# Gate logits of one image from one two-block product, a wait left out, and layer norms moved to GpSimd

## The chip, the cores and the metric

The kernel runs on the 8 cores of one Trainium2 chip, each core working on its own 2 of the 16 images; the cores do not talk to each other. The metric is device microseconds of the slowest core. In the text PE is TensorE, ACT is ScalarE, DVE is VectorE, POOL is GpSimd. Line numbers (L806) are those of the kernel before, unless the kernel after is named.

## What is computed

Each image is a list of 1024 tokens of 64 channels. The reference applies three residual layers:

```python
x = x + attention_1(group_norm(x))            # softmax over all 1024 tokens, 1 head
t = x
t = t + causal_attention_2(layer_norm(t))     # softmax over the earlier tokens
u = layer_norm(t)                             # over the 64 channels, no scale or bias
logits = u @ gate_w.T + gate_b                # (1024 tokens, 32 experts)
probs = softmax(logits, axis=tokens)
topv, topi = the 8 largest probs of every expert
pooled[e] = sum_k topv[k, e] * u[topi[k, e]]
out[e] = gelu(pooled[e] @ w1[e] + b1[e]) @ w2[e] + b2[e]
t[topi[k, e]] += topv[k, e] * out[e]
```

## The kernel before, in words

The 1024 tokens of an image are 8 tiles of 128. Every engine has its program written out by hand. The four big engines walk through a common list of numbered slots; tables say at which slot each piece of work stands on each engine. `SIDES` gives a piece of side work (a norm, a projection, a transpose) its slot, `LATER` shifts it on one engine, and waits on semaphores join the engines. What stands earlier in an engine's list must finish being issued before what stands later, so a wait holds all that is behind it.

Attention runs in six phases: one for each image in layer 1 and two (query halves, called 0 and 1, tiles of even and of odd number) for each image in the causal layer 2. The last two, phases 4 and 5, are the two halves of image 1. While PE makes their scores, the engines finish image 0: `f2.out` turns the attention result into the residual stream `t2` (L779 on PE, L1379 and L1385 on DVE), `l2.stat` takes mean and variance (L1391 to L1398 on DVE) and the reciprocal root (L1207 on POOL), `l2.norm` writes the normed tiles `u_all` (L1403 and L610 on DVE, L1032 on ACT, L610 on POOL).

The gate logits need u, but the kernel does not wait for u. It transposes the raw `t2` (`moe.tr`, L794 on PE, four tiles of one half, result in 64 rows), copies the transpose out of PSUM (L1094 on ACT, into 64 rows of `ut`), multiplies by a gate matrix whose mean over the channels is taken out (`moe.lg`, L806 on PE, four small matmuls), and scales the product by the reciprocal root (L1418 on DVE, into `by_token`). That happens four times, for image 0 and image 1, half 0 and half 1. Later `moe.tn` (L813) transposes `by_token` so that experts lie on rows.

After the last scores comes a serial tail: the softmax row sums (`f2.rs`, L757 on PE), `f2.out`, the last norms and logits, the top 8 of each expert (L1425, L1518 on DVE), the gates (L1171 on ACT, L1523 and L1529 on DVE), their transpose (L975 on PE), the pooling (L987), the expert's two layers (L998, L1177, L1015), the final sums (L1024) and the stores. `sum_diag` (L981) is the first PE instruction that stands behind a wait for POOL's last norm.

`WARM` puts matmuls without a use (L895) at chosen places, so that PE is busy while it waits. At two points of the slot list, the row sums and the output of image 1's second half, the count is 0, but the wait that stands ahead of them is still made:

```python
if (name, n) in WARM:
    pe.wait_ge(out_copied, len(PHASES))
    keep_warm((name, n))
side(name, n)
```

`out_copied` is counted up by ACT when it has copied the phase's result out of PSUM (L1133). The point "turn" stands ahead of the transpose of the gates (L975).

`ACT_NORMS` and `POOL_NORMS` say how many of the 4 tiles of a half's norm go to ACT and to POOL; the rest is DVE's. A norm named `BY_POOL` is POOL's alone: it needs neither the shift that DVE makes (L1403) nor DVE and ACT.

Of the kernel before, what the change touches and what calls it, by code (L numbers as in the profile page):

```python
# [23 lines left out]
ALU = mybir.AluOpType  # L24
# [50 lines left out]
def units_of(d):  # L75
# [3 lines left out]
    if PHASES[d][0] == 2:  # L79
# [40 lines left out]
    },  # L120
    "act": {
        ("p1.proj3", 1): -4, ("r2a", 0): -2, ("r2a", 1): -2, ("l2.norm0", 0): -16, ("moe.tr0", 0): -1,
        ("l2.norm1", 0): -1, ("moe.tr1", 0): -1, ("moe.tr0", 1): 11, ("moe.tn0", 1): 5, ("moe.tn1", 1): 5,
# [51 lines left out]
    "start": 36, "project": 23, ("f2.rs1", 1): 0, ("f2.out1", 1): 0, "turn": 20, "hidden": 0, "sums": 13,  # L175
# [47 lines left out]
def half_of(name):  # L223

    return (name[:-1], int(name[-1])) if name[:2] in ("f2", "l2") or name[:3] == "moe" else (name, None)
# [31 lines left out]
def count_increments():  # L257
# [7 lines left out]
    def side(name, n):  # L265
        stem = half_of(name)[0]
        for step in STEPS.get(stem, []):
            if (name, n) != BY_POOL or step == "vp":
                inc(chain_of(name), (name, n, step))
# [54 lines left out]
def build_layers(nc, ctx, x, x_t, out, by_channel, bo, gate_b, image_mask, b1_rows, b2_rows, w1, w2, shape_masks,  # L324
# [90 lines left out]
    gate_centred = sb("gate_centred", [P, E])  # L415
# [116 lines left out]
    def set_of(n, a):  # L532

        return 2 * n + a + 1
# [1087 lines left out]
```

## Time and profile before

| | before |
|---|---|
| median of 3 runs | 153.71 us (153.66 to 154.48) |
| the profiled execution's own time | 154.59 us |
| its span, first to last instruction, slowest core | 152.8 us |
| spans of the 8 cores | 149.8 to 152.8 us |
| PE busy (on the profiled core, core 7) | 135.1 us, 88% |
| DVE, ACT, POOL busy | 99.3, 67.5, 54.1 us |
| chain that ended last, by engine | PE 65%, DVE 14%, ACT 7%, issue 4%, DMA 4%, POOL 2% |
| granted PE clock, mean of die 0 and die 1 | 0.959 and 0.949 of full |

The trace holds one execution, and its page shows the slowest core. The span leaves out some 1.8 us that the execution's own time includes (154.59 less 152.8). Busy shares alone tell little here, since the stages have different limits: PE is nearly full until about 124 us on this core, and has gaps behind that. The row "granted clock" is the share of 2.4 GHz that PE was given; 0.50 means 1.2 GHz.

### The profile page before, as it was taken

How to read it: one execution, taken by the hardware profiler on the slowest of the kernel's cores; microseconds unless marked ns; L12 is line 12 of the kernel's file. 1: busy time of each engine (PE TensorE's matmuls, PEld its weight loads, DVE VectorE, ACT ScalarE, POOL GpSimd, SP SyncE). 2: the span in 40 equal slices, each digit the busy share in tenths (PEclk: the TensorE clock that was granted, in tenths of full speed). 3: DMA queues.
4: the chain of work that ended last, by engine and by line, in shares of the span. 5: the costliest groups of instructions: out<-in, count | busy, mean ns of one | idle time of the engine just before them, and what ended most of it. 6: DMA issues, size and time to landing. Idle time of an engine off the chain costs nothing.

```text
span 152.8 us, 2752 instructions; the slowest of 8 cores (149.8 to 152.8 us)
## 1 busy us (share of the span) xinstructions
PE 135.1 (88%) x978; PEld 85.1 (56%) x978; DVE 99.3 (65%) x288; ACT 67.5 (44%) x134; POOL 54.1 (35%) x55
## 2 busy tenths in 40 slices
PE   7399848989999998999999987998999988878991
PEld 7396426755445263243565443664568557777690
DVE  0466996899999428864678953679764476764021
ACT  1626514534534145368453478435545341542200
POOL 6035730033543910737770320191442217700000
PEclk9999995699999999999999999999999999758999
DMA  3799993000000000000000000000000000000004
GB/s 97 174 293 283 313 270 135 0 0 0 0 0 4 0 2 0 0 0 0 4 0 0 2 0 0 4 2 0 4 0 0 0 4 0 2 0 0 4 6 137
DMA packets 3344, 6.66 MB, mean 44 GB/s; under 512 B 762, under 2 KB 2554, under 8 KB 3074
## 3 DMA queue, kind: packets, MB, share of 16 engines
q1 hardware_dynamic: 2178, 5.77, 12.7%
q10 hardware_dynamic: 1152, 0.71, 1.9%
q8 instruction: 8, 0.13, 0.4%
q14 instruction: 6, 0.05, 0.1%
HBM read 5.95 MB, written 0.52 MB: 42 GB/s over the span
## 4 chain that ended last, share of the span: by engine, by line
PE 65%; DVE 14%; ACT 7%; issue 4%; DMA 4%; POOL 2%; ACTq 0%; DVEq 0%; POOLq 0%
PE values_out L888 16%; PE scores L867 10%; PE maxima_in L841 8%; PE scores L869 7%; DVE maxima L1457 5%; DMA masks_f<-in_shape_masks 4%; ACT probs L1124 4%; PE proj_ps L779 3%; PE values_out L895 2%; PE fin_ps L757 2%; PE fin_ps L820 1%; PE maxima_in L987 1%; DVE queries_lo L1449 1%; PE maxima_in L806 1%; PE proj_ps L1015 1%
## 5 line engine op out<-in xcount | busy, mean ns | idle before, releaser
L1124 ACT ACTIVATE probs<-scores 128x512 f32<-128x512 f32 (+3 forms) x62 | 31.2, 517 | 35.5 <-PE scores L869 32.7
L1457 DVE TENSOR_REDUCE maxima<-maxima_in 128x1 f32<-128x512 f32 (+3 forms) x62 | 34.2, 580 | 7.5 <-PE maxima_in L841 6.9
L867 PE MATMUL scores<-queries_lo,keys_hi 72*128 72x512 f32 (+3 forms) x62 | 27.0, 435 | 2.5 <-ACT probs L1124 1.3
L586 POOL TENSOR_TENSOR prob_sum<-prob_sum,probs 128x1024 f32<-128x1024 f32 (+2 forms) x11 | 22.2, 2022 | 18.8 <-ACT probs L1124 9.6
L841 PE MATMUL maxima_in<-keys,queries 128*128 128x512 f32 (+3 forms) x62 | 23.8, 421 | 1.2 <-DVE maxima L1457 0.6
L869 PE MATMUL scores<-queries,keys 128*128 128x512 f32 (+3 forms) x62 | 23.2, 374 | 0.0
L867 PEld LDWEIGHTS scores<-queries_lo,keys_hi 72*128 72x128 f32 x62 | 12.4, 200 | 14.2 <-ACT probs L1124 9.3
L1207 POOL TENSOR_TENSOR ln_rstd<-ln_var,minus_half 128x4 f32<-128x4 f32 (+1 forms) x6 | 8.4, 1408 | 25.0 <-DVE ln_var L1398 25.0
L888 PE MATMUL values_out<-probs,x_sb 128*64 128x512 f32 x64 | 17.0, 616 | 0.2
L841 PEld LDWEIGHTS maxima_in<-keys,queries 128*128 128x128 f32 x62 | 12.0, 203 | 8.1 <-issue 5.5
L869 PEld LDWEIGHTS scores<-queries,keys 128*128 128x128 f32 x62 | 12.4, 200 | 0.8
L888 PE MATMUL values_out<-probs,normed 128*64 128x512 f32 (+3 forms) x60 | 12.0, 453 | 0.5 <-ACT probs L1124 0.3
L895 PE MATMUL values_out<-warm 128*128 128x128 bf16 x92 | 9.9, 300 | 1.0 <-DVE warm L1459 1.0
L895 PEld LDWEIGHTS values_out<-warm 128*128 128x128 bf16 x92 | 9.2, 144 | 1.1 <-DVE warm L1459 1.0
L1133 ACT COPY out_raw<-values_out 128x512 f32<-128x512 f32 x6 | 3.5, 586 | 8.6 <-PE values_out L888 8.6
L1220 POOL TENSOR_TENSOR x_bias<-x_sb,bias_full 128x512 f32<-128x512 f32 x2 | 2.6, 1276 | 12.5 <-DVE bias_full L1343 12.5
L1449 DVE TENSOR_TENSOR queries_lo<-fin_ps,block_rows_sb 8x512 fp32r<-8x512 f32 x6 | 4.1, 689 | 3.9 <-PE fin_ps L820 3.8
L888 PEld LDWEIGHTS values_out<-probs,x_sb 128*64 128x64 f32 x64 | 3.3, 135 | 5.4 <-issue 3.2
L586 DVE TENSOR_TENSOR prob_sum<-prob_sum,probs 128x1024 f32<-128x1024 f32 (+1 forms) x5 | 5.3, 1058 | 0.6 <-ACT probs L1124 0.5
L888 PEld LDWEIGHTS values_out<-probs,normed 128*64 128x64 f32 x60 | 3.2, 134 | 3.4 <-issue 1.6
L820 PE MATMUL fin_ps<-masks_f,neg_max 128*8 128x128 f32 x16 | 3.1, 274 | 2.0 <-DVE neg_max L1442 2.0
L757 PE MATMUL fin_ps<-prob_sum,ones_f 128*32 128x128 f32 x96 | 3.9, 278 | 0.9 <-ACT out_raw L1133 0.7
(209 smaller groups left out, 213.2 us busy)
## 6 DMA issues: line engine op xcount, KB each, us to landing
w_sb<-in_w SPq DMA_DIRECT2D x2, 2048.0 KB, 16.1
xt<-in_x_t SPq DMA_DIRECT2D x2, 256.0 KB, 4.8
x_sb<-in_x SPq DMA_DIRECT2D x2, 256.0 KB, 7.7
out<-t_all SPq DMA_DIRECT2D x5, 64.0 KB, 1.7
out<-t_all ACTq DMA_DIRECT2D x3, 64.0 KB, 1.8
channel_consts<-in_by_channel ACTq DMA_DIRECT2D x1, 176.5 KB, 7.6
masks_f<-in_shape_masks ACTq DMA_DIRECT2D x2, 64.0 KB, 7.3
masks_f<-in_shape_masks ACTq DMA_DIRECT2D x1, 128.0 KB, 8.8
```

The source lines that it names most:

```text
L586: ins = ops.tensor_tensor(view(total[:, :]), view(base[:, :]), view(new), ALU.add)
L757: mm = pe.matmul(fin_ps[r * 32:(r + 1) * 32, at:at + (hi - lo) // P * 32], ones_f[:, 0:32], source[:, lo:hi].rearrange("p (k q) -> p k q", ...
L820: pe.matmul(fin_ps[C:KROWS, 0:P], neg_max[int(name[1])][:, :], ident_f[:, :], start=True, stop=True).then_inc(fin_step, 1)
L841: pe.matmul(maxima_in[:, p % NM, 0:w * P], queries[s][n][:, c * P:(c + 1) * P], keys[s][n][:, h * HALF:h * HALF + w * P], start=not diagon ...
L867: pe.matmul(bank, keys_hi[s][n][:, key_cols(t)], queries_lo[s][n][:, columns], start=not masked, stop=False, skip_group_check=masked)
L869: pe.matmul(bank, keys[s][n][:, key_cols(t)], queries[s][n][:, columns], start=False, stop=True, skip_group_check=masked).then_inc(scores_ ...
L888: mm = pe.matmul(values_out[part * C:(part + 1) * C, j0 * P:HALF], v_sb[:, t, :], probs[:, i % NP, lo:hi], start=i == 0, stop=i == last[pa ...
L895: pe.matmul(values_out[:, 0:P], warm[:, :], warm[:, :], start=True, stop=True)
L1124: nc.scalar.activation(probs[:, i % NP, lo:hi], scores[:, (PHASE_START[d] // GRAIN + u) % NST, 0:hi - lo], ACT.Exp, scale=SCALE).then_inc( ...
L1207: T.tensor_tensor(of_half(ln_rstd[:, :], a), of_half(ln_var[:, :], a), of_half(minus_half[:, :], a), ALU.pow).then_inc(norm_step, 1)
L1449: V.tensor_tensor(queries_lo[s][n][C:KROWS, half_cols(a)].rearrange("r (c t) -> r c t", t=P), fin_ps[C:KROWS, 0:P].unsqueeze(1).to_broadca ...
L1457: V.reduce_max(maxima[s][:, c, h:h + 1], maxima_in[:, p % NM, 0:w * P], AX.X).then_inc(maxima_taken, 1)
```

## The change

1. Image 0's gate logits are made at once for both halves. `moe.tr` and `moe.lg` of image 0 go, and `moe.pairs` and `moe.both` come. `moe.pairs` transposes four pairs of tiles (128 columns each, the channels of an even tile and of the odd one behind it), ACT copies 128 rows instead of two times 64, and `moe.both` multiplies by `gate_pair`, a 128 by 64 matrix with the gate matrix in two diagonal blocks and zeros elsewhere. DVE scales 256 columns at once. `gate_pair` is set to zero by POOL near the start (L1251 of the kernel after) and filled by two DVE instructions where `gate_centred` was filled by one.
2. The two WARM entries of count 0 go, and with them the wait for `out_copied` ahead of the last row sums and the last output. The count at "turn" goes from 20 to 30.
3. Both halves of image 1's last norm are `BY_POOL`: POOL makes 8 tiles instead of 5, ACT 0 instead of 2, DVE 0 instead of 1, and DVE's L1403 goes as well.

```diff
-    ("r2b", 1): 834, ("f2.out1", 0): 834, ("l2.stat1", 0): 882, ("moe.tr0", 0): 882, ("l2.norm1", 0): 898,
-    ("moe.lg0", 0): 898, ("f2.rs0", 1): 913, ("f2.out0", 1): 929, ("moe.tr1", 0): 930, ("moe.lg1", 0): 945,
+    ("r2b", 1): 834, ("f2.out1", 0): 834, ("l2.stat1", 0): 882, ("l2.norm1", 0): 898, ("f2.rs0", 1): 913,
+    ("f2.out0", 1): 929, ("moe.pairs", 0): 930, ("moe.both", 0): 945, ("l2.stat0", 1): 975, ("moe.tr0", 1): 979,
...
 WARM = {
-    "start": 36, "project": 23, ("f2.rs1", 1): 0, ("f2.out1", 1): 0, "turn": 20, "hidden": 0, "sums": 13,
+    "start": 36, "project": 23, "turn": 30, "hidden": 0, "sums": 13,
 }
...
 ACT_NORMS = {
-    ("l1.norm", 0): 1, ("l1.norm", 1): 3, ("l2.norm0", 0): 2, ("l2.norm1", 0): 1, ("l2.norm0", 1): 2,
+    ("l1.norm", 0): 1, ("l1.norm", 1): 3, ("l2.norm0", 0): 2, ("l2.norm1", 0): 1, ("l2.norm0", 1): 0,
     ("l2.norm1", 1): 0,
 }
-BY_POOL = ("l2.norm1", B - 1)
+BY_POOL = [("l2.norm0", B - 1), ("l2.norm1", B - 1)]
 POOL_NORMS = {
-    ("l1.norm", 0): 1, ("l1.norm", 1): 1, ("l2.norm0", 0): 1, ("l2.norm1", 0): 0, ("l2.norm0", 1): 1,
+    ("l1.norm", 0): 1, ("l1.norm", 1): 1, ("l2.norm0", 0): 1, ("l2.norm1", 0): 0, ("l2.norm0", 1): 4,
     ("l2.norm1", 1): 4,
 }
...
+            elif name == "moe.pairs":
+                pe.wait_ge(maxima_taken, done("maxima_taken", 2, B - 1, len(PIECES_2) - 1))
+                pe.wait_ge(fin_step, done("fin_step", "f2.out1", n, "t"))
+                transposes(maxima_in[:, 0, :], t2[n]).then_inc(raw_turned, 1)
+            elif name == "moe.both":
+                pe.wait_ge(raw_copied, set_of(n, None))
+                pe.wait_ge(fin_step, done("fin_step", "gc", 0, "gc"))
+                for j in range(NJ):
+                    mm = pe.matmul(logits_of(n, None)[:, j * 2 * E:(j + 1) * 2 * E], ut[:, j * P:(j + 1) * P],
+                                   gate_pair[:, :, :].rearrange("c a e -> c (a e)"), start=True, stop=True)
+                mm.then_inc(logits_made, 1)
...
-                if (name, n) in WARM:
-
-                    pe.wait_ge(out_copied, len(PHASES))
-                    keep_warm((name, n))
                 side(name, n)
...
+            elif name == "moe.pairs":
+                act.wait_ge(raw_turned, set_of(n, None))
+                nc.scalar.copy(ut[:, :], maxima_in[:, 0, :]).then_inc(raw_copied, 1)
...
+            elif name == "moe.both":
+                dve.wait_ge(norm_step, done("norm_step", "l2.stat1", n, "rs"))
+                dve.wait_ge(logits_made, set_of(n, None))
+                V.tensor_tensor(by_token[:, :, :].rearrange("p t (r x) -> p t r x", r=R)[:, :, :, n * QUADS:(n + 1) * QUADS],
+                                logits_of(n, None).rearrange("p (t r q) -> p t r q", t=NT, r=R),
+                                ln_rstd[:, :].unsqueeze(2).unsqueeze(3).to_broadcast([P, NT, R, QUADS]),
+                                ALU.mult).then_inc(logits_scaled, 1)
```

On PE, in phase 5 of the kernel before (the columns are line, operation, result and sources, shape, and how many in a row; `t_all` is the residual stream `t2`):

```order
L794 MATMUL maxima_in<-masks_f,t_all 64x128 x4
L867 MATMUL scores<-queries_lo,keys_hi 128x384
L869 MATMUL scores<-queries,keys 128x384
L779 MATMUL proj_ps<-channel_consts,out_raw 128x64 x4
L806 MATMUL maxima_in<-gate_centred,ut 128x32 x4
L865 MATMUL scores<-mask_k,ident_b 128x128
L867 MATMUL scores<-queries_lo,keys_hi 128x384
L869 MATMUL scores<-queries,keys 128x384
```

The same place in the kernel after, where L878 and L880 are the scores' two matmuls:

```order
L878 MATMUL scores<-queries_lo,keys_hi 128x384
L880 MATMUL scores<-queries,keys 128x384
L779 MATMUL proj_ps<-channel_consts,out_raw 128x64 x4
L876 MATMUL scores<-mask_k,ident_b 128x128
L878 MATMUL scores<-queries_lo,keys_hi 128x384
L880 MATMUL scores<-queries,keys 128x384
```

The four transposes and four gate matmuls of half 0 are gone from here. Further on in the same phase of the kernel after, the pair form stands where half 1's transposes and gate matmuls stood:

```order
L899 MATMUL values_out<-probs,normed 64x512 x2
L674 MATMUL maxima_in<-masks_f,t_all 128x128 x4
L876 MATMUL scores<-mask_k,ident_b 128x128
L878 MATMUL scores<-queries_lo,keys_hi 128x256
L880 MATMUL scores<-queries,keys 128x256
L899 MATMUL values_out<-probs,normed 64x384 x2
L797 MATMUL maxima_in<-gate_pair,ut 128x64 x4
```

Four transposes of 128 rows and four products of 64 columns now serve both halves.

On DVE in the tail of the kernel before, from the last variance to the first maxima:

```order
L1398 TENSOR_SCALAR ln_var<-ln_mv 128x4
L1418 TENSOR_TENSOR by_token<-maxima_in,ln_rstd 128x4x4x8
L1403 SCALAR_TENSOR_TENSOR ln_shift<-ln_mv,ln_rstd 128x4
L610 TENSOR_SCALAR u_all<-t_all,ln_mv,ln_rstd 128x64
L1418 TENSOR_TENSOR by_token<-scores,ln_rstd 128x4x4x8
L1425 MAX top_halves<-maxima_in 128x8 x2
```

and in the kernel after:

```order
L1408 TENSOR_SCALAR ln_var<-ln_mv 128x4
L1438 TENSOR_TENSOR by_token<-maxima_in,ln_rstd 128x4x4x8
L1438 TENSOR_TENSOR by_token<-scores,ln_rstd 128x4x4x8
L1445 MAX top_halves<-maxima_in 128x8 x2
```

Two instructions that stood between POOL's last reciprocal root and the last scaling of logits are gone.

## Rows read from the trace of the kernel before

**Rows 1.** The view of the cores: us from first to last instruction, granted clock.
```profile
core 0: 152.3 us, clock 0.944
...
core 7: 152.8 us, clock 0.955
```

**Rows 2.** The chain that ended last, 113 to 125 us: start, us, what.
```profile
114.31 0.44 PE maxima_in L794 x4
...
115.10 0.84 PE proj_ps L779 x8
...
115.94 1.00 PE maxima_in L806 x8
...
119.54 0.56 PE maxima_in L794 x4
...
121.24 1.00 PE maxima_in L806 x8
...
123.62 0.29 ACT probs L1124
```

**Rows 3.** Timeline of core 7, one row per instruction group: around the last exponentials.
```profile
123.93 0.43 DVE L586 TENSOR_TENSOR prob_sum<-prob_sum,probs 128x256 f32<-128x256 f32 x1 [0.50 <-ACT probs L1124]
...
125.19 0.64 PE L757 MATMUL fin_ps<-prob_sum,ones_f 128*32 128x128 f32 x16 [0.69 <-ACT out_raw L1133]
...
125.76 1.10 PE L779 MATMUL proj_ps<-channel_consts,out_raw 128*128 128x64 f32 x8
...
130.16 0.66 PE L813 MATMUL maxima_in<-masks_f,by_token 128*128 128x128 f32 x4
```

**Rows 4.** Timeline of core 7: the last reciprocal roots and what waits for them.
```profile
129.13 1.02 POOL L1207 TENSOR_TENSOR ln_rstd<-ln_var,minus_half 128x4 f32<-128x4 f32 x1 [0.78 <-DVE ln_var L1398]
...
130.62 0.17 DVE L1403 SCALAR_TENSOR_TENSOR ln_shift<-ln_mv,ln_rstd 128x4 f32<-128x4 f32 x1 [1.37 <-POOL ln_rstd L1207]
...
130.70 0.31 DVE L610 TENSOR_SCALAR u_all<-t_all,ln_mv,ln_rstd 128x64 f32<-128x64 f32 x1
...
130.92 0.28 DVE L1418 TENSOR_TENSOR by_token<-scores,ln_rstd 128x128 f32<-128x128 f32 x1
```

**Rows 5.** Busy time of core 7 by stretch; the third number from the end is the clock.
```profile
113.90:124.50 10.60, 10.60 (x85) 7.21 (x83) 5.32 (x23) 4.73 (x11) 2.30 (x2) 1.00 0.00 0
...
135.44:140.43 4.99, 4.99 (x28) 4.81 (x29) 1.96 (x8) 1.87 (x2) 0.00 (x0) 0.65 0.00 0
```

**Rows 6.** Timeline of core 7: the keep-warm matmuls, and the gates turned behind them.
```profile
132.25 2.34 PE L895 MATMUL values_out<-warm 128*128 128x128 bf16 x20
...
135.44 1.97 PE L975 MATMUL maxima_in<-masks_f,prob_sum 128*128 128x128 f32 x8 [0.84 <-DVE prob_sum L1529]
...
140.43 0.77 DVE L1545 COPY pooled<-maxima_in 64x16 f32<-64x16 f32 x4 [1.96 <-PE maxima_in L987]
```

**Rows 7.** Timeline of core 0, the same place.
```profile
133.37 2.34 PE L895 MATMUL values_out<-warm 128*128 128x128 bf16 x20
...
136.25 1.29 PE L975 MATMUL maxima_in<-masks_f,prob_sum 128*128 128x128 f32 x8 [0.54 <-DVE prob_sum L1529]
...
139.82 0.77 DVE L1545 COPY pooled<-maxima_in 64x16 f32<-64x16 f32 x4 [1.22 <-PE maxima_in L987]
```

**Rows 8.** Busy time of core 0 by stretch, columns as in rows 5.
```profile
130.00:136.00 6.00, 5.71 (x36) 5.32 (x36) 3.94 (x9) 3.08 (x6) 2.80 (x5) 0.50 0.01 1
```

**Rows 9.** Timeline of core 7: GpSimd's norms, VectorE beside them, the PE instruction behind them.
```profile
131.69 2.25 POOL L610 TENSOR_SCALAR u_all<-t_all,ln_mv,ln_rstd 128x64 f32<-128x64 f32 x4 [0.21 <-ACT u_all L1032]
...
134.69 1.29 DVE L1529 SCALAR_TENSOR_TENSOR prob_sum<-prob_sum 128x512 f32<-128x512 f32 x2
...
137.20 1.06 PE L981 MATMUL scores<-b_sb,sum_diag 128*128 128x256 f32 x2
```

**Rows 10.** Timeline of core 7, an earlier place: GpSimd beside VectorE's sums.
```profile
62.07 1.23 DVE L586 TENSOR_TENSOR prob_sum<-probs 128x1024 f32<-128x1024 f32 x1
...
62.14 2.67 POOL L1207 TENSOR_TENSOR ln_rstd<-ln_var,minus_half 128x8 f32<-128x8 f32 x1 [8.09 <-DVE ln_var L1398]
```

More of the change, by code:

```diff
@@ L118 @@
         ("f1.out", 0): -1, ("p2.qb", 0): 2, ("r2a", 0): 3, ("f1.out", 1): -2, ("p2.qa", 1): 16, ("p2.qb", 1): 31,
[1 row of a table removed]
[1 row of a table added]
     },
     "act": {
-        ("p1.proj3", 1): -4, ("r2a", 0): -2, ("r2a", 1): -2, ("l2.norm0", 0): -16, ("moe.tr0", 0): -1,
-        ("l2.norm1", 0): -1, ("moe.tr1", 0): -1, ("moe.tr0", 1): 11, ("moe.tn0", 1): 5, ("moe.tn1", 1): 5,
+        ("p1.proj3", 1): -4, ("r2a", 0): -2, ("r2a", 1): -2, ("l2.norm0", 0): -16, ("l2.norm1", 0): -1,
+        ("moe.pairs", 0): -1, ("moe.tr0", 1): 11, ("moe.tn0", 1): 5, ("moe.tn1", 1): 5,
     },
@@ L267, in side @@
         for step in STEPS.get(stem, []):
-            if (name, n) != BY_POOL or step == "vp":
+            if (name, n) not in BY_POOL or step == "vp":
                 inc(chain_of(name), (name, n, step))
@@ L414, in build_layers @@
     w2_sb = sb("w2_sb", [P, E, 2, C])
-    gate_centred = sb("gate_centred", [P, E])
+    gate_pair = sb("gate_pair", [P, 2, E])
     by_token = sb("by_token", [P, NT, P])
@@ L532, in set_of @@
     def set_of(n, a):
-        return 2 * n + a + 1
+        return 1 if n == 0 else 2 + a
     def logits_of(n, a):
-        return (maxima_in[:, NM - 1, :] if (n, a) != (1, 1) else scores[:, 0, :])[:, 0:NJ * E]
+        bank, width = (maxima_in[:, NM - 1, :], NT * E) if n == 0 else ((maxima_in[:, NM - 1, :], scores[:, 0, :])[a], NJ * E)
+        return bank[:, 0:width]
     def image_columns(ap, b):
@@ L798, in side @@
                 pe.wait_ge(raw_copied, set_of(n, a))
-                pe.wait_ge(fin_step, done("fin_step", "gc", 0, "gc"))
-                if (n, a) == (1, 1):
+                if a:
                     pe.wait_ge(exp_done, done("exp_done", len(PHASES) - 1, len(UNITS[-1]) - 1))
-                elif n or a:
+                else:
                     pe.wait_ge(logits_scaled, set_of(n, a) - 1)
@@ L806, in side @@
                     mm = pe.matmul(logits_of(n, a)[:, j * E:(j + 1) * E], ut[part, j * P:(j + 1) * P],
-                                   gate_centred[part, :], start=True, stop=True)
+                                   gate_pair[part, a, :], start=True, stop=True)
                 mm.then_inc(logits_made, 1)
@@ L978, in _ @@
         pe.wait_ge(experts_loaded, 64)
-        pe.wait_ge(norm_step, done("norm_step", *BY_POOL, "vp"))
+        pe.wait_ge(norm_step, done("norm_step", *BY_POOL[-1], "vp"))
         pe.wait_ge(expert_step, done("expert_step", "e.top", 0, "diag"))
@@ L1209, in side @@
             elif stem in ("l1.norm", "l2.norm") and POOL_NORMS[name, n]:
-                alone = (name, n) == BY_POOL
+                alone = (name, n) in BY_POOL
                 pool.wait_ge(norm_step, before(name, n, "vp")[0] if alone else done("norm_step", name, n, "shift"))
@@ L1241, in _ @@
         group_rstd(1)
+        T.memset(gate_pair[:, :, :], 0.0)
         T.memset(by_token[:, :, :].rearrange("p t (r x) -> p (t r) x", r=R)[:, :, B * QUADS:], 0.0)
@@ L1399, in side @@
                                 ALU.add).then_inc(norm_step, 1)
-            elif stem in ("l1.norm", "l2.norm") and (name, n) != BY_POOL:
+            elif stem in ("l1.norm", "l2.norm") and (name, n) not in BY_POOL:
                 dve.wait_ge(fin_step, out_added(name, n))
@@ L1409, in side @@
                 step("gc")
-                V.scalar_tensor_tensor(out=gate_centred[:, :].rearrange("c (r q) -> c r q", r=R),
-                                       in0=fin_ps[:, 0:E].rearrange("c (q r) -> c r q", r=R), scalar=-1.0 / C,
-                                       in1=const("gate_t").rearrange("c (q r) -> c r q", r=R),
-                                       op0=ALU.mult, op1=ALU.add).then_inc(fin_step, 1)
+                dve.wait_ge(consts_laid, 1)
+                for a, part in enumerate((first, second)):
+                    ins = V.scalar_tensor_tensor(out=gate_pair[part, a, :].rearrange("c (r q) -> c r q", r=R),
+                                                 in0=fin_ps[part, 0:E].rearrange("c (q r) -> c r q", r=R), scalar=-1.0 / C,
+                                                 in1=const("gate_t", part).rearrange("c (q r) -> c r q", r=R),
+                                                 op0=ALU.mult, op1=ALU.add)
+                ins.then_inc(fin_step, 1)
+            elif name == "moe.both":
[5 more added lines that the diff above has]
+                                ALU.mult).then_inc(logits_scaled, 1)
             elif stem == "moe.lg":
```

8 lines of the change are left out of this document (3 added, 5 removed), and 11 rows, old and new, of tables (LATER, SIDES).

## The prediction

> **What bounds the kernel now.** I read the view of the cores first: the slowest core is core 7 with 152.8 us, core 0 follows with 152.3 [rows 1]. So a gain has to reach two cores at least, and what they have in common counts more than what core 7 has alone. Then the busy time by stretch: from 113.9 to 124.5 us PE is busy for 10.60 of 10.60 us at full clock [rows 5]. The chain of waits agrees: there it is PE behind PE, the gate work of image 0 among it, and only at 123.62 does it pass to ACT's last exponential [rows 2]. Behind that, up to 135.44, lies a serial tail in which PE waits for DVE, ACT and POOL in turn; the timeline says for whom [rows 3, 4]. The kernel is bound by PE's work in the first stretch, and by latency behind it. All three parts of the change touch one of these two.
>
> **Image 0's logits in pairs.** Removed from PE's chain: 0.44 + 1.00 + 0.56 + 1.00 = 3.00 us [rows 2]. Added: four transposes of 128 rows and four products of 64 columns. Neither shape stands there now. The transposes cost between 0.44, what four of 64 rows took at best [rows 2], and 0.66, what four of 128 by 128 took in the tail (L813) [rows 3]; I take 0.60. The products: L779 also has 128 rows and 64 columns, four of them, and takes 0.84 in the chain; the present ones take 1.00 [rows 2]. I take 0.90, nearer to L779. The gain is 3.00 - 1.50 = 1.50, with ends 3.00 - 0.66 - 1.00 = 1.34 and 3.00 - 0.44 - 0.84 = 1.72. The trace has no row for what would happen if the removed work only uncovered another wait; then the gain is 0, and that is a rival below. I expect little of it: in the chain of this stretch the only stop for ACT is 0.29 us long [rows 2]. ACT copies once instead of twice, and DVE scales once instead of twice, both beside PE's work. Filling the gate matrix by two instructions and zeroing it lie far ahead, under attention; I cost them at nothing, and at most some 0.2 us each if that cover were gone.
>
> **No wait at the last row sums.** PE had finished its values 0.69 us before L757 started at 125.19, so at 124.50, and sat until ACT had copied them. L757 itself reads the sums, whose last addition ended at 123.93 + 0.43 = 124.36 [rows 3]. So it can start at once, and run under ACT's copy. What is late next is L779, which reads the copy: it can start when the copy is there, at 125.19, not at 125.76. Gain 0.57. At worst 0, if the last addition came that much later than PE's values. The first variance of image 1 and POOL's clearing of the hidden buffer do not move with this term; POOL had been idle for 0.78 us when the last variance came [rows 4], and 0.78 is more than 0.57, so they still hide, though only by 0.2.
>
> **Norms to POOL.** On the path, DVE started L1403 at 130.62, after POOL's last root, and the scaling of the last logits at 130.92 [rows 4]. Without L1403 and L610 between them the scaling starts 0.30 earlier. That is worth 0.30 where PE has the first transposes of the logits done by then, as on core 7, and 0 where PE at half clock is later than DVE; core 0 is at 0.50 of full clock there [rows 8], so I count nothing for it. POOL's side: 2.25 / 4 = 0.56 us for a tile [rows 9], 8 tiles 4.5 us. They start after the root, which now ends at 130.15 and moves 1.50 + 0.57 earlier, to 128.1, and end at 132.6. PE needs them at L981, which was at 137.20 [rows 9] and will be at about 134.6. So 2 us of cover.
>
> The row that speaks against this is an earlier one: POOL's root over 8 columns took 2.67 us beside DVE's additions [rows 10], against 1.02 over 4 columns [rows 4]. POOL seems to slow down or stand still while DVE adds two tiles. In the tail, L1529 is DVE's instruction of that kind, 1.29 us [rows 9], and POOL's last norms may run into it now. That makes 132.6 + 1.3 = 133.9, still ahead of 134.6.
> The Trainium skill has this as a rule (GPSIMD Engine Reference, Key points): GpSimd shares its SBUF interfaces with VectorE and is in contention with instructions of VectorE that have two SBUF inputs. The trace agrees, by the 2.67 us; the rule alone gives no other price here.
>
> **Thirty keep-warm matmuls instead of twenty.** Twenty took 2.34 us at half clock on both cores, 0.117 each [rows 6, 7]; ten more are 1.17. After them PE idled until the gates were ready, 0.84 on core 7 and 0.54 on core 0 [rows 6, 7]. So PE is late by 1.17 - 0.84 = 0.33 on core 7 and 1.17 - 0.54 = 0.63 on core 0, unless the clock rises among them (then 0).
> What it may bring: core 7 was at a mean of 0.65 of full clock from 135.44 to 140.43 [rows 5]. From the transpose of the gates (L975) to the pooled copy (L1545) it took 140.43 - 135.44 = 4.99 us; core 0, whose PE had idled less and whose L975 ran at 1.29 instead of 1.97, took 139.82 - 136.25 = 3.57 [rows 6, 7]. The cause by these rows is the longer idle time ahead of L975. If the ten fill it, core 7 gets back 1.42.
>
> **The sum.** Core 7: 1.50 + 0.57 + 0.30 - 0.33 + 1.42 = 3.46, so 149.3 us. Core 0: 1.50 + 0.57 + 0 - 0.63 = 1.44, so 152.3 - 1.44 = 150.9. Core 0 is then the slowest, and the span falls from 152.8 to 150.9, by 1.9. The profiled execution took 154.59, which becomes 152.7. It stood 0.88 above the median of the runs, 153.71. I carry the difference over to the median: 153.71 - 1.9 = **151.8 us**. If the median runs had no core that suffered as core 7 did, the gain is that of core 0, 1.44 (152.3). If no core is at half clock for long in the new tail, it is 1.50 + 0.57 + 0.30 = 2.4 (151.3).
>
> **Rivals.**
> 1. *The removed PE work was a cover.* Scores go through two PSUM banks, so PE may have to wait for ACT's exponentials where the gate work stood. For it: the stop of 0.29 at the end of the chain shows that PE and ACT are close where the tiles get short [rows 2]. Against it: PE still has values, sums and outputs to put between, and is busy all through [rows 5]. The first term is then 0, and 0.57 + 0.30 - 0.63 = 0.24 is left: 153.5 us.
> 2. *The clock falls in the dense stretch* (the one on the other side). It is full there now [rows 5], and half in the tail [rows 8]. The stretch loses matmuls and perhaps gets small waits. At half clock the same eight transposes took 1.97 instead of 1.29 [rows 6, 7], some 1.5 times as long, so each microsecond of the 9 that the stretch will last costs 0.5. The gain of 1.9 is used up when the clock falls 3.8 us sooner on the slowest core; if it fell at the stretch's start, 4.5 us would be lost: 151.8 + 4.5 = 156.3. What speaks against it is that PE stays nearly full.
> 3. *POOL's norms become the bound.* The point is 2 us of delay at L981, beyond the 1.3 of L1529 it takes contention with the top-8 instructions too. At the ratio of 2.67 to 1.02 a tile would cost 1.46, eight 11.8, the end would be at 139.9 and PE late by 5.3: 157. But POOL's 2.25 for four was measured beside those same instructions [rows 9].
> 4. *The low clock shrinks.* Thirty matmuls and the tighter row sums keep PE fuller, and no core is slow for long: the three first terms 2.4 in all, and as an estimate another 0.6 on a core like core 0, whose chain after the row sums no longer runs at half clock: 3.0, so 150.7.
>
> **How the numbers follow.** Forecast, 151.2 to 152.5: 0.62. Rival 4, 150.6 to 151.2: 0.14. Rival 1, or a first term under half its size, 152.6 to 153.7: 0.15. Rival 2: 0.06. Rival 3: 0.03. No change within 0.5% is within 0.77 us, which is about what a measurement of this kernel can tell. Faster by more (under 152.9) holds the forecast, rival 4 and a third of rival 1: 0.81. Within: two thirds of rival 1 and a small part of rival 2: 0.12. Slower: 0.07. The range from 150.7 to 153.3 leaves out the two slow rivals, a part of rival 1 and the edge of rival 4.
>
> **What would show each step.** In the profile after, the chain from 113 us has one group of transposes (about 0.6) and one of gate products (about 0.9) for image 0, and the last exponential starts near 122.1. L757's successor has no idle time that ACT's copy of the values ends, and the output's matmuls start some 0.05 us behind that copy. DVE scales the last logits within 0.5 us of POOL's last root. POOL's eight norms end before `sum_diag`'s matmul starts, and PE does not wait for them. There is no idle time ahead of the gates' transpose, and on no core is the clock low behind it. Wrong would be: new idle time of PE for ACT between 113 and 122; a half clock before 122; or L975 later after the gates than 0.7 us.

## The result: 0.5% faster, and a new delay behind the last instruction

| | before | after |
|---|---|---|
| median of 20 runs each | 154.29 us | 153.56 us |
| the profiled execution's own time | 154.59 us | 153.54 us |
| its span, slowest core | 152.8 us (core 7) | 151.7 us (core 2) |
| PE, DVE, ACT, POOL busy on that core | 135.1, 99.3, 67.5, 54.1 us | 135.2, 98.9, 66.3, 55.9 us |
| chain that ended last | PE 65%, DVE 14%, ACT 7% | PE 70%, DVE 12%, ACT 8% |

The ratio after to before is 0.9951, with a 95% interval of 0.9927 to 0.9975: 0.75 us less, with ends 0.4 and 1.1. Forecast were 1.9 less, and 151.8 us; the time lies above the whole range of 150.7 to 153.3. The three runs of before on which the forecast stood, 153.71 in the median, belong to the lower ones of the twenty, which explains 0.58 of the miss of 1.76. From 154.29 the forecast gain of 1.9 would have led to 152.4. The rest of the miss, about 1.2, is the change itself: it gave two fifths of what was worked out. (In some executions of either kernel the cores of one die are slower at a lower clock than those of the other; the medians hold them, the ratio leaves them out.)

The view of the cores of the kernel after; [rows 1] has the slowest of before:

```profile
core 1: 147.6 us, clock 0.965
core 2: 151.7 us, clock 0.921
...
core 7: 150.9 us, clock 0.932
```

**Up to the last exponential the gain is there.** The chain that ended last, core 2 of the kernel after (start us, us, what):

```profile
118.40 0.59 PE maxima_in L674 x4
...
120.13 1.03 PE maxima_in L797 x8
...
122.36 0.22 issue
122.59 0.60 PE maxima_in L806 x4
123.19 0.39 PE values_out L899 x4
...
123.60 0.59 ACT out_raw L1142
124.20 0.04 issue
124.24 1.10 PE proj_ps L779 x8
```

One group of transposes (L674, 0.59) and one of products (L797, 1.03) stand where four groups stood, 3.00 us in all [rows 2]: 1.38 less. But PE is idle for 0.22 ahead of L806, the first transposes of image 1's half 0, and the last values (L899) stand behind these. The transposes wait for the residual stream that DVE adds (L1395), and DVE first scales image 0's 256 columns (L1431). The order is that of before, on PE and on DVE. There, on core 7, the addition (L1385) was done before PE had finished its last scores (L869), and the transposes (L794) followed at once:

```profile
122.35 0.29 DVE L1418 TENSOR_TENSOR by_token<-maxima_in,ln_rstd 128x128 f32<-128x128 f32 x1 [2.37 <-PE maxima_in L806]
...
123.01 0.42 DVE L1385 TENSOR_TENSOR t_all<-t_all,t 128x256 f32<-128x256 f32 x1
...
123.31 0.28 PE L869 MATMUL scores<-queries,keys 128*128 128x128 f32 x1
...
123.53 0.60 PE L794 MATMUL maxima_in<-masks_f,t_all 128*64 128x128 f32 x4
```

In after, core 2, the addition ends 0.11 behind the scores:

```profile
121.27 0.42 DVE L1431 TENSOR_TENSOR by_token<-maxima_in,ln_rstd 128x256 f32<-128x256 f32 x1 [2.42 <-PE maxima_in L797]
...
122.06 0.42 DVE L1395 TENSOR_TENSOR t_all<-t_all,t 128x256 f32<-128x256 f32 x1
...
122.09 0.28 PE L880 MATMUL scores<-queries,keys 128*128 128x128 f32 x1
```

The joined scaling takes 0.13 longer than the one of half the columns, and the last scores start 0.82 behind the scaling's start instead of 0.96. Together that is the 0.27 by which the copy of the values comes later behind the last exponential (1.20 instead of 0.93 us, on each core). That is the first thing that the forecast did not have.

**The wait at the row sums is gone, as forecast.** Timeline of core 4 of the kernel after (start, us, engine, line, operation, how many, and in brackets the idle time before and who ended it):

```profile
122.49 0.65 PE L757 MATMUL fin_ps<-prob_sum,ones_f 128*32 128x128 f32 x16
122.61 0.59 ACT L1142 COPY out_raw<-values_out 128x512 f32<-128x512 f32 x1 [0.93 <-PE values_out L899]
...
123.25 1.10 PE L779 MATMUL proj_ps<-channel_consts,out_raw 128*128 128x64 f32 x8
...
124.39 0.42 DVE L1389 TENSOR_TENSOR t_all<-proj_ps,recip 128x256 f32<-128x256 f32 x1 [0.66 <-PE proj_ps L779]
...
126.61 1.02 POOL L1216 TENSOR_TENSOR ln_rstd<-ln_var,minus_half 128x4 f32<-128x4 f32 x1 [0.48 <-DVE ln_var L1408]
127.73 4.61 POOL L610 TENSOR_SCALAR u_all<-t_all,ln_mv,ln_rstd 128x64 f32<-128x64 f32 x8
...
128.17 0.29 DVE L1438 TENSOR_TENSOR by_token<-scores,ln_rstd 128x128 f32<-128x128 f32 x1 [1.44 <-PE scores L817]
```

L757 starts 0.12 ahead of ACT's copy, where it had waited 0.69 for it [rows 3]. From the copy to DVE's scale it takes 124.39 - 122.61 = 1.78 us; in before it was 2.35 on each core. POOL's last root still hides: it had been idle for 0.48 when the variance came. The last scaling starts 1.56 behind the root, in before 1.79 (130.92 less 129.13 [rows 4]). POOL's eight norms take 4.61 and end at 132.34, and no engine waits for them.

**The new cost is at the end.** SyncE waits for the last stores. Its waits on core 7 of before, and then on cores 2 and 4 of after (engine, line, waited for: us, times, longest):

```profile
SPq L320 <- DMA out<-t_all: 1.5, 1, 1.5
```

```profile
SPq L319 <- DMA out<-t_all: 2.6, 1, 2.6
...
SPq L319 <- DMA out<-t_all: 2.8, 1, 2.8
```

In before the eight cores wait 1.5 to 1.7 us (mean 1.58), in after 1.9 to 2.8 (mean 2.34). Nothing in the kernel's own work there was edited. What differs is seen in the DMA view of after, core 2, between 149.9 and 151.7 us, the last part of the stores (shares in tenths and GB/s in 40 slices of 0.045 us, then the queues):

```profile
DMA  0000000000000001000000000000000000000000
GB/s 0 0 0 0 0 0 0 0 0 0 11 23 23 23 11 23 11 23 23 11 0 0 0 0 0 0 0 0 0 0 0 0 0 0 0 0 0 0 0 0
DMA packets 18, 0.01 MB, mean 5 GB/s; under 512 B 2, under 2 KB 18, under 8 KB 18
## 3 DMA queue, kind: packets, MB, share of 16 engines
q10 hardware_dynamic: 9, 0.00, 0.9%
q1 hardware_dynamic: 9, 0.00, 0.8%
```

Of the 1152 packets of the stores 18 are late, nine of each of the two store queues, after a gap of nearly half a microsecond in which nothing is moved. The view of 148.5 to 150.6 us has what they stood behind, a packet of kind "instruction":

```profile
q14 instruction: 1, 0.01, 1.5%
```

1.5% of 16 engines over 2.1 us is 0.5 us of one engine. That packet holds 8 KB, by its kind a piece of an engine's program. It begins at 149.87 and ends at 150.39. The first of the 18 starts at 150.38, and they follow one another, as on one DMA engine that was held by it (the trace does not name the engine). On seven of the eight cores exactly 18 store packets start behind this packet's end, on the eighth 24. In before the same packet stands where nobody moves anything, 6.6 us ahead of the last store's end (core 7, 145.0 to 145.6 us):

```profile
q14 instruction: 1, 0.01, 5.5%
```

Read from the packets' own times, this last piece begins, counted back from the end of the last store: 6.3 to 6.6 us in before, 0.9 to 1.8 us in after, on all eight cores.

### The profile page after: what moved, and what is told of

Read it like the earlier page. It is cut to its first block, busy times and chain, and to the rows that moved or that the text cites. A ratio compares the mean times of both kernels' runs of the same rounds, so it can differ in the third digit from the quotient of the medians.

```text
span 151.7 us, 2741 instructions; the slowest of 8 cores (147.6 to 151.7 us)
## 1 busy us (share of the span) xinstructions
PE 135.2 (89%) x976; PEld 84.1 (55%) x976; DVE 98.9 (65%) x286; ACT 66.3 (44%) x131; POOL 55.9 (37%) x59
## 3 DMA queue, kind: packets, MB, share of 16 engines
q10 hardware_dynamic: 1152, 0.71, 1.7%
## 4 chain that ended last, share of the span: by engine, by line
PE 70%; DVE 12%; ACT 8%; DMA 4%; issue 3%; POOL 1%; ACTq 0%; DVEq 0%; POOLq 0%
PE values_out L899 16%; PE scores L878 8%; PE maxima_in L852 8%; DVE maxima L1477 6%; PE scores L880 6%; ACT probs L1133 4%; PE proj_ps L779 4%; DMA masks_f<-in_shape_masks 4%; PE values_out L906 3%; PE fin_ps L757 2%; PE fin_ps L831 2%; PE proj_ps L1022 1%; PE scores L1005 1%; PE maxima_in L824 1%; PE maxima_in L994 1%
## 5 line engine op out<-in xcount | busy, mean ns | idle before, releaser
L878 PE MATMUL scores<-queries_lo,keys_hi 72*128 72x512 f32 (+3 forms) x62 | 26.1, 422 | 2.1 <-ACT probs L1133 1.5
L852 PE MATMUL maxima_in<-keys,queries 128*128 128x512 f32 (+3 forms) x62 | 24.4, 435 | 1.6 <-DVE maxima L1477 1.5
L880 PE MATMUL scores<-queries,keys 128*128 128x512 f32 (+3 forms) x62 | 22.4, 362 | 0.0
L878 PEld LDWEIGHTS scores<-queries_lo,keys_hi 72*128 72x128 f32 x62 | 11.9, 193 | 13.9 <-ACT probs L1133 10.1
L899 PE MATMUL values_out<-probs,x_sb 128*64 128x512 f32 x64 | 17.0, 616 | 0.2
L899 PE MATMUL values_out<-probs,normed 128*64 128x512 f32 (+3 forms) x60 | 12.0, 453 | 0.5 <-ACT probs L1133 0.3
L880 PEld LDWEIGHTS scores<-queries,keys 128*128 128x128 f32 x62 | 12.0, 193 | 0.7
L899 PEld LDWEIGHTS values_out<-probs,x_sb 128*64 128x64 f32 x64 | 3.2, 135 | 5.4 <-issue 3.2
L610 POOL TENSOR_SCALAR u_all<-t_all,ln_mv,ln_rstd 128x64 f32<-128x64 f32 x9 | 5.1, 584 | 1.3 <-DVE ln_shift L1413 1.1
L899 PEld LDWEIGHTS values_out<-probs,normed 128*64 128x64 f32 x60 | 3.2, 134 | 3.4 <-issue 1.8
```

The source lines that it names most:

```text
L610: ins = ops.tensor_scalar(dst[:, t, :], src[:, t, :], ln_mv[:, t, 0:1], ln_rstd[:, t:t + 1], ALU.subtract, ALU.mult)
L852: pe.matmul(maxima_in[:, p % NM, 0:w * P], queries[s][n][:, c * P:(c + 1) * P], keys[s][n][:, h * HALF:h * HALF + w * P], start=not diagon ...
L878: pe.matmul(bank, keys_hi[s][n][:, key_cols(t)], queries_lo[s][n][:, columns], start=not masked, stop=False, skip_group_check=masked)
L880: pe.matmul(bank, keys[s][n][:, key_cols(t)], queries[s][n][:, columns], start=False, stop=True, skip_group_check=masked).then_inc(scores_ ...
L899: mm = pe.matmul(values_out[part * C:(part + 1) * C, j0 * P:HALF], v_sb[:, t, :], probs[:, i % NP, lo:hi], start=i == 0, stop=i == last[pa ...
```

## The experiments

The texts on record name their theories by letters. Theory A: the miss comes from chance, the granted clock near the start of the one execution that was profiled. Theory B: it comes from the end of the stores, which belongs to the program. Theory F, formed out of B: the cost is the fetch of an instruction block whose place is set by how many instructions ACT has. Rival G: the longer wait comes from POOL's eight norms or from the missing wait. Ratios are to the kernel before, run on the same chip in the same rounds, with 95% intervals. The experiments were run in three sets, each on a chip of its own: rows 1 to 4; rows 5 to 7 and 9; rows 8, 10 and 11. The kernel after was in none of the last two sets, so a difference between rows of different sets is less sure than the intervals say.

| kernel | ratio | interval | SyncE's wait for the stores, by core |
|---|---|---|---|
| before again | 1.0009 | 0.9972 to 1.0046 | 1.5 to 1.7 |
| after again | 0.9953 | 0.9918 to 0.9989 | 2.0 to 3.2 |
| pairs alone | 0.9928 | 0.9894 to 0.9963 | 1.5 to 1.7 |
| thirty keep-warm matmuls alone | 0.9998 | 0.9966 to 1.0030 | 1.5 to 1.8 |
| norms on POOL alone | 1.0061 | 1.0024 to 1.0098 | 1.8 to 2.6 |
| after + six small ACT copies | 0.9860 | 0.9813 to 0.9906 | 1.5 to 1.7 |
| after, norms as before | 0.9862 | 0.9822 to 0.9902 | 1.5 to 1.7 |
| six copies + the wait put back | 0.9966 | 0.9944 to 0.9988 | 1.5 to 1.7 |
| six copies + one DVE step later | 0.9823 | 0.9785 to 0.9861 | 1.5 to 1.7 |
| norms as before + one DVE step later | 0.9833 | 0.9807 to 0.9859 | 1.5 to 1.8 |
| the same, twenty keep-warm matmuls | 0.9832 | 0.9805 to 0.9859 | 1.5 to 1.7 |

**Both kernels once more**, without an edit.

> The kernel before, once more, to see what of the two profiles belongs to the kernels and what to the execution. Measured: changed kernel against before 0.9951, some 0.75 us, where 1.9 was forecast. In the changed profile 5 of 8 cores had a half clock for a part of 10 to 20 us, before only 2; and the wait for the last stores was 2.6 us against 1.7. Theory A (chance of the execution): this second profile of before shows half clock between 10 and 20 us on other cores than the first one, on 2 to 6 of them, the stores' wait anywhere between 1.5 and 2.8, and a ratio of 0.998 to 1.002. Theory B (the change costs at the start or at the stores): this profile looks like the first one of before, at most 2 cores at half clock between 10 and 20 us, and a stores' wait of 1.5 to 1.8 us on every core.

> The changed kernel once more, beside before on the same chip. Theory A: ratio 0.993 to 0.997 again, but start and stores in its profile as mixed as in the second profile of before; compared from the last exponential to the last copy it is 0.6 us shorter on the mean core, and up to the last exponential 1.3 to 1.6 shorter on cores with the same clock at the start. Theory B: again most cores at half clock between 10 and 20 us, and the stores' wait at 2.6 or more on most cores.

Before came out at 1.0009, after at 0.9953. The last exponential starts at 122.37 in the mean of the cores of this profile of before, at 122.66 in the first. So the profile that the forecast was read from was not a rare one at that point, and chance explains the base, not the size of the gain. The wait for the stores is 1.5 to 1.7 us again in before, on all cores, and 2.0 to 3.2 in after, so the longer one belongs to the changed program, as theory B says. With the start theory B was wrong: between 10 and 20 us seven of the eight cores of this profile of before have a granted clock of 0.67 to 0.84, in the first profile only one was that low. The half clock at the start is chance, as theory A has it.

**The pairs alone** (the wait, the norms and the count of 20 as before; against the kernel after):

```diff
-    "start": 36, "project": 23, "turn": 30, "hidden": 0, "sums": 13,
+    "start": 36, "project": 23, ("f2.rs1", 1): 0, ("f2.out1", 1): 0, "turn": 20, "hidden": 0, "sums": 13,
...
+                if (name, n) in WARM:
+
+                    pe.wait_ge(out_copied, len(PHASES))
+                    keep_warm((name, n))
...
-BY_POOL = [("l2.norm0", B - 1), ("l2.norm1", B - 1)]
+BY_POOL = [("l2.norm1", B - 1)]
```

> Part 1 of the change alone: image 0's logits in pairs, with the wait at the last row sums, twenty keep-warm matmuls and the norms as before. If my sum was right in its first term this is 1.5 us faster on every core, ratio about 0.990, and better than the whole change. If PE's removed work was a cover, its chain shows new waits for ACT between 113 and 122 us and the ratio is 0.996 or more. If the whole change loses its gain by parts 2 and 3, this one is clearly faster than the changed kernel; if it loses it at the start or the stores by part 1, this one is as slow as the changed kernel, 0.995.

Measured: 0.9928, 1.1 us less, of the 1.50 of the forecast. The interval goes from 0.6 to 1.6 us, so 1.50 is not excluded by the time alone. From the last exponential to the copy of the values it takes 1.20 us on each core, in before 0.93: the 0.27 belong to this part. The wait for the stores is that of before. So the first part pays, and does not bring the new cost.

**Thirty keep-warm matmuls alone** (`"turn": 20` to `30` in the kernel before).

> Before with thirty instead of twenty keep-warm matmuls ahead of the gates' transpose, nothing else. Profile theory (mine): PE late by 0.3 to 0.6 us on cores at half clock there, nothing on the others, and a clock that is full behind it on all cores; the slowest core decides, so between 0.5 us slower and 0.5 us faster, ratio 0.997 to 1.003. Rival: the ten extra take back what the other parts give, ratio 1.004 or more.

Measured: 0.9998, nothing. Of before's eight cores only core 7 had lost its clock behind the gates' transpose [rows 5]; the profile of before taken again has one such core too (core 6: 4.93 us from that transpose to the pooled copy, the others 3.46 to 3.56). With thirty none is left, in this kernel or in any other with thirty. That is none of 64 cores in eight profiles with thirty, against five of 40 in five profiles with twenty. It saves 1.4 to 1.5 us on such a core. The cost is small. From the start of DVE's last product (L1529) to the gates' transpose it takes 0.75 us on all cores of before; in this kernel seven cores have the same and one 0.06 more, not the 0.3 to 0.6 that was expected at half clock, and in after four cores take 1.00 to 1.07.

**The norms alone** (the diff of the change's third part, in the kernel before).

> Before with only the norms moved to POOL. My prediction gave this 0.30 us on cores at full clock. Theory F: if two ACT instructions and their waits less are enough to move the last fetch into the stores, SP's wait is 2.0 to 3.2 and the kernel is 0.2 to 1.0 us slower than before, ratio 1.001 to 1.007; if not, the fetch is at 6.5 us and the ratio 0.998 to 1.000. Rival G with POOL's norms as cause: SP's wait above 2.0 with the fetch where it was.

Measured: 1.0061, slower by 0.9 us. By itself this part is a loss, and the traces show what it is likely to be made of. The last scaling comes 1.58 us behind the root on five cores, as meant, and up to 2.86 on the others, where PE is at half clock. The stores' waits are 1.8 to 2.6 us (mean 2.2), and the last instruction packet begins 1.2 to 1.9 us ahead of the end. Core 7 of this kernel:

```profile
SPq L320 <- DMA out<-t_all: 2.6, 1, 2.6
```

The part that has no line near the stores brings the delay there. It takes two activations off ACT: the page counts 134 instructions of ACT in before and 132 here. That leaves rival G's form with POOL's norms open here, since both were edited; the next run parts them.

**Six copies of one column on ACT, added to the kernel after.** This gives ACT's program its length back, and changes nothing on POOL.

```diff
+            if slot == 300:
+                for k in range(6):
+                    nc.scalar.copy(act_pad[:, k:k + 1], channel_consts[:, 0:1])
```

> The changed kernel with six more instructions on ACT, in the middle of the kernel (slot 300), each a copy of one column that nothing reads. In both profiles of the changed kernel the last instruction fetch of queue q14 lies inside the final stores, 0.9 to 2.0 us ahead of the last store's end, and SP waits 2.0 to 3.2 us for the stores; in the profiles of before, of the pairs alone and of thirty keep-warm matmuls alone it lies 6.3 to 6.6 us ahead and SP waits 1.5 to 1.8. Theory F (fetch): the change took 3 instructions and their waits off ACT's list and so moved the last block's fetch into the stores; six instructions more move it back to 6.5 us ahead, SP waits 1.5 to 1.8 again, and the time falls by 0.4 to 1.2 us, to a ratio of 0.987 to 0.992. Rival G: the stores wait for something that POOL's eight norms or the missing wait bring; then SP's wait stays at 2.0 to 3.2 and the ratio at 0.995.

Measured: 0.9860, a little better than the forecast of theory F. Six instructions more, and the kernel is 1.4 us faster than the one without them (0.9951), as an estimate 0.6 to 2.2 by the two intervals. Core 3, SyncE's wait:

```profile
SPq L319 <- DMA out<-t_all: 1.7, 1, 1.7
```

The last instruction piece now begins 6.6 to 6.9 us ahead of the last store's end. POOL has 59 instructions on the page here as in after, so it is not POOL's program that is being fetched, and rival G is refuted: eight norms on POOL and the missing wait are both here, and SyncE's wait is short on every core. That the piece is ACT's may be seen a second time. Timeline of ACT on core 7, in after and then in this kernel:

```profile
141.87 0.30 ACT L1191 COPY probs<-scores 128x32 f32<-128x32 f32 x2 [0.58 <-PE scores L1013]
```

```profile
140.23 0.31 DVE L1575 COPY probs<-scores 128x32 f32<-128x32 f32 x2 [3.21 <-PE scores L1014]
140.51 0.30 ACT L1195 COPY probs<-scores 128x32 f32<-128x32 f32 x2 [0.88 <-PE scores L1014]
```

ACT and DVE copy the two halves of one result, released by the same matmuls, and start together in after (DVE at 141.88). Here ACT starts 0.28 behind DVE, and the expert's output comes 0.27 later. In the three kernels with the six copies it is 0.26 to 0.28 on all 24 cores, in no kernel without them. The likely reason is that with six instructions more ACT meets the seam between two blocks just there, and with the length of before while it waits for the final sums, where it pays nothing. No run shows the seam itself.

**The norms put back, the rest as after.**

```diff
-    ("l1.norm", 0): 1, ("l1.norm", 1): 3, ("l2.norm0", 0): 2, ("l2.norm1", 0): 1, ("l2.norm0", 1): 0,
+    ("l1.norm", 0): 1, ("l1.norm", 1): 3, ("l2.norm0", 0): 2, ("l2.norm1", 0): 1, ("l2.norm0", 1): 2,
...
-BY_POOL = [("l2.norm0", B - 1), ("l2.norm1", B - 1)]
+BY_POOL = [("l2.norm1", B - 1)]
...
-    ("l1.norm", 0): 1, ("l1.norm", 1): 1, ("l2.norm0", 0): 1, ("l2.norm1", 0): 0, ("l2.norm0", 1): 4,
+    ("l1.norm", 0): 1, ("l1.norm", 1): 1, ("l2.norm0", 0): 1, ("l2.norm1", 0): 0, ("l2.norm0", 1): 1,
```

> The changed kernel with image 1's last norms as before (ACT 2, DVE 1 and POOL 1 tiles of the first half). Theory F: ACT has its 2 instructions and their waits again, the fetch is 6.5 us ahead of the end, SP's wait 1.5 to 1.8 and the time 0.4 to 1.2 us lower than the changed kernel's by the stores, less up to 0.3 us for the norm's two DVE instructions that are back on the path: ratio 0.988 to 0.993. Rival G with the missing wait as its cause: SP's wait stays above 2.0.

Measured: 0.9862, the same as with the six copies. ACT has 133 instructions on the page, the piece begins 6.3 to 6.6 us ahead. So no gain of the move of the norms is seen, and without it the fetch falls well by itself. The two kernels are not alike in all else, though: the one with the copies also pays the 0.27 above, which may hide a gain of that size.

**The wait put back, six copies kept.**

```diff
-    "start": 36, "project": 23, "turn": 30, "hidden": 0, "sums": 13,
+    "start": 36, "project": 23, ("f2.rs1", 1): 0, ("f2.out1", 1): 0, "turn": 30, "hidden": 0, "sums": 13,
...
+                if (name, n) in WARM:
+
+                    pe.wait_ge(out_copied, len(PHASES))
+                    keep_warm((name, n))
```

> The changed kernel with the six added one-column copies on ACT, and with before's wait for the copied values (and the matmuls ahead of it) put back at the last row sums. It prices the change's second part by itself, against the kernel with the six copies alone (ratio 0.986). Theory of the prediction: the row sums start behind the copy again, so from that copy to DVE's scale it takes 2.35 us as before, not 1.79; the time is 0.5 us longer, ratio 0.989 to 0.990. Rival: the values' copy isn't the last thing that DVE needs for the scale, because the memory-set of GpSimd or the first half's work is later; then it stays at 0.986. SP's wait for the stores stays at 1.5 to 1.8 us on every core in either case, since ACT's instructions are not touched.

(The counts are 0, so no matmul comes back with the wait.)

Measured: 0.9966 and 153.62 us, against 0.9860 and 152.42 us with the six copies alone, in another set on another chip: 1.2 us more by the medians, 1.6 by the ratios. Both are more than the expected 0.5. The direct step is the expected one, 2.36 us from copy to scale instead of 1.78. The two profiles differ in the clock too, which neither side had expected. Busy time of core 7 from 124 to 136 us, without and then with the wait (as in [rows 5], the third number from the end is the granted clock):

```profile
124.00:136.00 12.00, 9.65 (x92) 8.54 (x92) 8.27 (x27) 4.86 (x7) 7.70 (x11) 1.00 0.00 1
```

```profile
124.00:136.00 12.00, 10.87 (x80) 9.61 (x80) 7.70 (x27) 3.62 (x7) 7.60 (x11) 0.72 0.01 2
```

Without the wait cores 1 and 7 keep 2.4 GHz through the whole tail; with it all eight fall to 1.2 GHz for 6 us or more. From POOL's root to the last scaling it then takes 2.46 in the mean, without the wait 1.94. That is one execution of each, and it is not shown that the wait causes the fall: in the kernel with the copies and the DVE step below, which has no wait either, no core keeps 2.4 GHz through this stretch, and six of eight are at 0.72 as here.

**DVE's scaling of image 0 one step later.** The lines above show L806 waiting for what stands behind it. One number of DVE's table moves it behind the residual addition.

```diff
-    ("f2.rs0", 1): 14, ("f2.out0", 1): 27, ("moe.both", 0): 5,
+    ("f2.rs0", 1): 14, ("f2.out0", 1): 27, ("moe.both", 0): 12,
```

> The changed kernel with the six ACT instructions, and DVE's scaling of image 0's logits moved behind the second residual sum (L1389 and L1395 of the changed kernel), so that image 1's first transposes no longer wait for it. In the changed profile PE stands idle 0.22 us ahead of these transposes and then holds the last values behind 0.60 us of them, 1.20 from the last exponential to the copy of the values where before had 0.93. If the order on DVE is the cause, the idle time goes and that distance falls to 0.93 to 1.05; time 0.1 to 0.3 us below the kernel with the six instructions alone. Rival: the transposes cost PE the same wherever they stand; distance 1.15 to 1.2 and no difference.

> The changed kernel with norm 0's steps back on ACT (as before's third part), with DVE's expert sum (moe.both) put behind the first half's output, and without any added copy. Theory of the fetch: ACT's instruction count is that of before, so SP's wait for the stores is 1.5 to 1.8 us on every core; from the last exponential to the values' copy it takes 0.8 us instead of 1.2; with both the ratio is 0.981 to 0.984, about 151.6 to 152.0 us. Rival: the gain of the reordering needs the six copies' own small delays; then the ratio stays at 0.986.

> The same kernel, and the keep-warm matmuls ahead of the turning step back from 30 to 20. Theory of the prediction: on cores at half clock the step from DVE's product to the first matmul behind the keep-warm work falls from 1.0 to 0.75 us, so up to 0.3 us less on those cores, ratio 0.979 to 0.983. Rival: ten matmuls fewer let the granted clock fall behind the turning step on some cores, 1.4 us more from that matmul to the pooled copy on these (as core 7 of before showed it); the ratio then is the same as with 30 or above it.

(The "expert sum" of the second text is this scaling.)

Measured: 0.9823 with the six copies, 0.9833 with the norms back instead (151.74 us), 0.9832 with twenty keep-warm matmuls on top. These are one result. Against the same kernels without the step it is some 0.5 us, which the intervals do not part from nothing; what is clear is the distance in the trace, 0.82 on every core of all three. The timeline of core 5 of the second:

```profile
121.67 0.60 PE L806 MATMUL maxima_in<-masks_f,t_all 128*64 128x128 f32 x4
121.87 0.28 ACT L1133 ACTIVATE probs<-scores 128x128 f32<-128x128 f32 x1 [0.61 <-PE scores L880]
...
122.20 0.44 PE L899 MATMUL values_out<-probs,normed 128*64 128x128 f32 x4
...
122.69 0.59 ACT L1142 COPY out_raw<-values_out 128x512 f32<-128x512 f32 x1 [0.54 <-PE values_out L899]
```

L806 now starts ahead of ACT's last exponential, and the copy comes 0.82 behind that exponential's start, in before 0.93, in after 1.20. The kernel without added copies, with the two good parts of the change and this number, is the best that was found: 1.7% under before, 1.2% under after. With twenty matmuls one core (core 4) takes 4.93 us from the gates' transpose to the pooled copy, as core 7 of before did, and the median does not show it.

## Why the prediction was wrong, by its own steps

- **"Norms to POOL" is the step that failed.** Its working followed POOL's time and DVE's, and took nothing for ACT, which only loses two instructions. Just this moved ACT's last instruction fetch from 6.6 us ahead of the end into the stores. Cost: a mean of 2.34 - 1.58 = 0.76 us in the wait, but the slowest core sets the time, and the delay differs by core. In whole kernels, the one with the norms alone is slower by 0.9 (0.4 to 1.5), and after is slower than after with six copies by 1.4 (0.6 to 2.2). No term of the sum stood for anything behind the final sums.
- **Its own gain of 0.30 did not come through.** The last scaling is 0.23 earlier on cores at full clock. Only two cores of after were at full clock there. In the mean over cores the step takes 1.92 in after and 2.02 in before, and the kernels with the norms back and with the six copies (0.9862 and 0.9860) show no gain. POOL's time was right: 8 norms took 4.61, by the rows 4.5, and what the prediction had added for L1529 did not come; on core 4 that instruction ran beside the norms for only 0.4 us.
- **The pairs: right in kind, 1.50 too large.** The chain lost 1.38. The last exponential starts at 122.37 to 122.77 in the mean of cores in three kernels without pairs, and at 121.09 to 121.78 in five with them and the change's own DVE order, 1.2 earlier. The next link takes 0.27 of it back. The kernel with the pairs alone shows 1.1 (0.6 to 1.6). The forecast had looked for a new stop of PE for ACT and took DVE's joined scaling to be hidden beside PE's work. The stop was for DVE: the scaling of 256 columns stands in front of an addition that PE needs, as the one of 128 did, and is longer.
- **No wait: right.** Forecast 0.57, measured 2.35 - 1.78 = 0.57. That the kernel with the wait put back was 1.2 to 1.6 slower is more than the forecast had, and the rest is not explained.
- **Keep-warm: right as a mechanism, wrong in the sum.** The low clock of core 7 was regained, and PE is late by 0.25 to 0.32 on half the cores of after, by 0.06 at most in the kernel with the thirty alone. But 1.42 was booked as core 7's gain as though that core were always the slowest. In the profiles with twenty matmuls none, one or two cores of eight have it, not always the same, and its worth in the median is nothing.
- **The rivals.** None of the four was it. Rival 1 would have given about the measured time (153.5) for another reason: the first term did not vanish.

Sum with the measured terms: -1.20 + 0.27 - 0.57 + 0.76 = -0.74, against -0.75 measured. This fits better than it may, since the terms are means over cores, and the earlier last scaling (0.10 in the mean) and the keep-warm matmuls are left out. For the two kernels with the fetch repaired the same sum leaves some 0.6 to 0.9 us unexplained (norms back: -1.20 + 0.27 - 0.57 = -1.5, measured -2.1; six copies: 0.27 less gain by ACT's seam, so -1.2, measured -2.2). Part can be the clock in the tail, part that the slowest core gains more than the mean where a delay that differs by core goes. That stays open.

## What to carry to other kernels

Taking work off an engine that has time to spare is not free by that alone: it can move the places at which its program is fetched. After any edit look at the last packets of kind "instruction" and at the wait for the last stores, and if a packet has moved among them, shift it by a few instructions before judging the edit. And where two small steps are joined into one, look at what stands behind the joined, longer one in the list of the engine that finishes it.

## What the runs showed of the hardware that was not expected

- An instruction fetch shows up among the DMA packets. At 8 KB it took 0.3 to 0.6 us where it stood ahead of the stores, and 0.5 to 1.4 us among the stores of after, where 18 store packets (24 on one core) started only behind it. Six instructions of ACT that compute nothing moved it away, and the kernel was 1.4 us of 154 faster.
- The page of the profile lists two such queues, q8 with 16 KB a packet and q14 with 8 KB (0.13 MB in 8, 0.05 MB in 6). The Trainium skill (Runtime: NRT & Kernel Launch, Instruction fetch mechanics) says that each engine's instruction memory is refilled by its own DMA queue in blocks of 16 KiB while the current block runs, and that crossing a boundary is mostly hidden. The trace agrees on queues of their own and on the mostly. Two places were found where it is not hidden: 0.76 us in the mean where the packet falls among the last stores, and, if the reading above is right, 0.27 us where ACT meets the seam on the chain. The 8 KB of q14 differ from the block size, and the measurement decides.
- In after and in after with six copies, cores 4 and 6 and cores 1 and 7 keep 2.4 GHz through the tail; no core of before did, in either of its profiles, nor any core of the three kernels with the DVE step. What lets a core keep it is not shown.
